# Second cross-attention of a two-layer decoder: where the value products and the next batch's preparation stand among the steps

## What was changed

The units get new places. The next batch's queries come first, at step 0; key blocks at steps 1, 3 and 8; value blocks at steps 1, 2 and 5; the finishing units at steps 2, 4 and 6. The 39 maxima are ordered by key block, not by tile, and stand at steps 3 to 21, one to three a step; before they stood at steps 6 to 19. The unit that turns the maxima into a row moves from step 21 to 22. The bf16 copy of the keys (`narrow`) is made block by block. `weigh` is called in odd steps only, for two steps at a time (those 3 and 2 steps back).

```diff
-        UNITS, MAXIMA, TURN = 51, 11, 50
-        QALL, QT, LAST_V = 3, 4, 8
-        VALUES = {5: 0, 6: 1, 8: 2}
-        TURN_SUMS, TURN_CAT, OUT = 7, 9, 10
+        plan = {0: ["queries four", "queries"], 1: ["keys 0", "values 0"], 2: ["values 1", "sums"],
+                3: ["keys 1"], 4: ["turn cat"], 5: ["values 2"], 6: ["out"], 8: ["keys 2"], 22: ["turn maxima"]}
+        MAXIMA_BY = [0, 0, 0, 1, 3, 4, 6, 8, 9, 12, 14, 16, 19, 21, 23, 25, 27, 30, 32, 34, 37, 39]
+        for i in range(3 * TILES):
+            step = [at for at, by in enumerate(MAXIMA_BY) if by <= i][-1] + 1
+            plan.setdefault(step, []).append(f"maximum {i}")
...
-        plan = {0: [0], 1: [1], 2: [2, 3], 3: [4, 5], 4: [6, TURN_SUMS], 5: [LAST_V, TURN_CAT], 6: [OUT], 21: [TURN]}
-        FIRST, AFTER = 6, 20
-        for i in range(3 * TILES):
-            plan.setdefault(FIRST + i * (AFTER - FIRST) // (3 * TILES), []).append(MAXIMA + i)
...
             def stack_keys(b, u):
 
-                sp.wait_ge(s_ufree, unit(b - 1, QALL))
+                sp.wait_ge(s_ufree, unit(b - 1, LAST_KEYS) + 1)
...
-                    sp.wait_ge(s_unit, unit(b - 1, LAST_V) + 1)
+                    sp.wait_ge(s_unit, unit(b - 1, LAST_KEYS) + 1)
...
-                elif i < TURN:
-                    t_, part = (i - MAXIMA) // 3, (i - MAXIMA) % 3
+                elif i in MAXIMA:
+                    part, t_ = MAXIMA[i] // TILES, MAXIMA[i] % TILES
                     lo, hi = THIRDS[part]
-                    if i == MAXIMA:
-                        pe.wait_ge(s_k16, b + 2)
+                    if t_ == 0:
+                        pe.wait_ge(s_k16, 3 * (b + 1) + part + 1)
+                    if MAXIMA[i] == 0:
                         pe.wait_ge(s_q16, b + 2)
...
                     score(b, u, s)
                     for i in units[first:first + 1]:
                         do(b, 1 - u, i)
-                    if s >= LAG:
-                        weigh(b, u, s - LAG)
-                    elif tail:
-                        weigh(b - 1, 1 - u, NS - LAG + s)
+                    for back in range(LAG + 1, LAG - 1, -1) if s % 2 else ():
+                        if s >= back:
+                            weigh(b, u, s - back)
+                        elif tail:
+                            weigh(b - 1, 1 - u, NS + s - back)
                     for i in units[first + 1:]:
                         do(b, 1 - u, i)
...
-            def narrow(b):
-
-                act.wait_ge(s_ufree, unit(b, QALL))
-                act.wait_ge(s_high, 3 * (b + 2))
-                act.activation(k16[:, :], khigh[:, :].bitcast(F32), ACT.Copy).then_inc(s_k16, 1)
+            def narrow(b, third):
+
+                if not (isinstance(b, int) and b == -1):
+                    act.wait_ge(s_ufree, unit(b, 0))
+                act.wait_ge(s_high, 3 * (b + 1) + third + 1)
+                lo, hi = THIRDS[third]
+                act.activation(k16[:, lo:hi], khigh[:, lo:hi].bitcast(F32), ACT.Copy).then_inc(s_k16, 1)
...
-                    if prep and s < 3:
-                        keep_high(b, s)
-                    if prep and s == 2:
+                    if prep and s == 0:
                         keep_high_queries(b)
-                        narrow(b)
...
+                    for third in range(3):
+                        i = place[f"keys {third}"]
+                        if prep and i in plan.get(s, []):
+                            keep_high(b, third)
+                        if prep and i in plan.get(s - 1, []):
+                            narrow(b, third)
```

More of the change, by code:

```diff
@@ L1921, in cross_attention_1 @@
         s_half = n.sem("c1_s_half")
-        UNITS, MAXIMA, TURN = 51, 11, 50
-        QALL, QT, LAST_V = 3, 4, 8
-        VALUES = {5: 0, 6: 1, 8: 2}
-        TURN_SUMS, TURN_CAT, OUT = 7, 9, 10
+        plan = {0: ["queries four", "queries"], 1: ["keys 0", "values 0"], 2: ["values 1", "sums"],
[4 more added lines that the diff above has]
+            plan.setdefault(step, []).append(f"maximum {i}")
+        names = [name for s in range(NS) for name in plan.get(s, [])]
+        place = {name: i for i, name in enumerate(names)}
+        plan = {s: [place[name] for name in plan[s]] for s in plan}
+        UNITS = len(names)
+        QALL, QT, TURN = place["queries four"], place["queries"], place["turn maxima"]
+        KEYS = {place[f"keys {j}"]: j for j in range(3)}
+        VALUES = {place[f"values {j}"]: j for j in range(3)}
+        MAXIMA = {place[f"maximum {j}"]: j for j in range(3 * TILES)}
+        LAST_KEYS, LAST_MAXIMUM = place["keys 2"], place[f"maximum {3 * TILES - 1}"]
+        TURN_SUMS, TURN_CAT, OUT = place["sums"], place["turn cat"], place["out"]
         TAIL = [TURN_SUMS, TURN_CAT, OUT]
@@ L1940, in counts @@
                 return 1
-            return {TURN_SUMS - 1: 2, LAST_V: 3}.get(i, 1)
-        plan = {0: [0], 1: [1], 2: [2, 3], 3: [4, 5], 4: [6, TURN_SUMS], 5: [LAST_V, TURN_CAT], 6: [OUT], 21: [TURN]}
-        FIRST, AFTER = 6, 20
-        for i in range(3 * TILES):
-            plan.setdefault(FIRST + i * (AFTER - FIRST) // (3 * TILES), []).append(MAXIMA + i)
+            return 2 if i + 1 in TAIL else 1
         first_plan = [i for i in range(UNITS) if i not in TAIL]
@@ L2015, in do @@
                 bank = i % SLOTS
-                if i < 3:
-                    lo, hi = THIRDS[i]
+                if i in KEYS:
+                    lo, hi = THIRDS[KEYS[i]]
                     t = pe.matmul(aux[:, bank, 0:hi - lo], k["wk2"][:, :], ctxT[u][:, lo:hi], start=True, stop=True)
@@ L2116, in _, with keep_high @@
         def _(act):
-            def keep_high(b, i):
-                if i == 0 and not (isinstance(b, int) and b == -1):
+            def keep_high(b, third):
+                if third == 0 and not (isinstance(b, int) and b == -1):
                     act.wait_ge(s_stack, 12 * 16 * (b + 1))
-                    act.wait_ge(s_k16, b + 1)
-                lo, hi = THIRDS[i]
+                    act.wait_ge(s_k16, 3 * (b + 1))
+                lo, hi = THIRDS[third]
+                i = place[f"keys {third}"]
                 act.wait_ge(s_unit, unit(b, i) + 1)
@@ L2147, in batch @@
                                        ACT.Exp).then_inc(s_exp, 1)
-                    if prep and s < 3:
-                        keep_high(b, s)
-                    if prep and s == 2:
+                    if prep and s == 0:
                         keep_high_queries(b)
-                        narrow(b)
-            for i in range(3):
-                keep_high(-1, i)
+                    for third in range(3):
+                        i = place[f"keys {third}"]
+                        if prep and i in plan.get(s, []):
+                            keep_high(b, third)
+                        if prep and i in plan.get(s - 1, []):
+                            narrow(b, third)
             keep_high_queries(-1)
-            narrow(-1)
+            for third in range(3):
+                keep_high(-1, third)
+                narrow(-1, third)
             batches(act, batch)
@@ L2211, in take @@
                 j = b + 1
-                if i < 3:
-                    lo, hi = THIRDS[i]
-                    dve.wait_ge(s_high, 3 * j + i + 1)
+                if i in KEYS:
+                    lo, hi = THIRDS[KEYS[i]]
+                    dve.wait_ge(s_high, 3 * j + KEYS[i] + 1)
                     dve.scalar_tensor_tensor(out=klow[:, lo:hi], in0=bank[:, 0:hi - lo], scalar=k["bk2"][:, 0:1],
                                              in1=khigh[:, lo:hi].bitcast(F32), op0=ALU.add,
-                                             op1=ALU.subtract).then_inc(s_ufree, 1)
+                                             op1=ALU.subtract).then_inc(s_ufree, counts(b, i))
                 elif i == QALL:
@@ L2258, in take @@
                     dve.tensor_reduce(mx[0:m, t_, part:part + 1], bank[0:m, 0:hi - lo], AX_X,
-                                      ALU.max).then_inc(s_ufree, 1)
-                    if i == TURN - 1:
+                                      ALU.max).then_inc(s_ufree, counts(b, i))
+                    if i == LAST_MAXIMUM:
                         dve.wait_ge(s_ufree, unit(b, i) + 1)
```

## The computation

```python
def _L1_xattn_ref(x_to, x_from, Wq, bq, Wk, bk, Wv, bv, Wo, bo):
    q = jnp.einsum('btf,hfd->bhtd', x_to, Wq) + bq[None, :, None, :]
    k = jnp.einsum('bsf,hfd->bhsd', x_from, Wk) + bk[None, :, None, :]
    v = jnp.einsum('bsf,hfd->bhsd', x_from, Wv) + bv[None, :, None, :]
    scores = jnp.einsum('bhtd,bhsd->bhts', q, k) / jnp.sqrt(jnp.float32(DH))
    attn = jax.nn.softmax(scores, axis=-1)
    out = jnp.einsum('bhts,bhsd->bhtd', attn, v)
    concat = jnp.transpose(out, (0, 2, 1, 3)).reshape(out.shape[0], out.shape[2], H * DH)
    return concat @ Wo.T + bo
```

## The kernel as it stood

| | |
|---|---|
| median of three runs | 2690.88 us |
| the profiled execution: time, span of its core | 2690.65 us, 2688.9 us |
| mean granted TensorE clock | 0.952 |
| TensorE matmuls (PE) busy | 2544.2 us, 95% of the span |
| weight loads (PEld) busy | 1805.1 us, 67% |
| VectorE (DVE) busy | 1683.0 us, 63% |
| ScalarE (ACT) busy | 1346.2 us, 50% |

### Its profile

How to read it: one execution, slowest core, us unless ns; L and a number is a source line. 1 busy time by engine, 2 the same in 40 slices (tenths; PEclk the granted TensorE clock), 3 DMA queues, 4 the chain that set the end, 5 groups by cost and what they waited for, 6 DMA issues and landing times. The chain is left out here.

```text
span 2688.9 us, 43379 instructions
## 1 busy us (share of the span) xinstructions
PE 2544.2 (95%) x13772; PEld 1805.1 (67%) x13772; DVE 1683.0 (63%) x3282; ACT 1346.2 (50%) x2306; POOL 953.8 (35%) x569
## 2 busy tenths in 40 slices
PE   8889999999999999999999979769999999999898
PEld 8767777777777777777777768544454544544676
DVE  5756665666666556666566568876767767674422
ACT  0345544554455445554454456414566565656554
POOL 1035555545554555455555612121121211211111
PEclk6699999999999999999999979868999999999899
DMA  3020000000000000000000000023232322311000
GB/s 97 1 92 23 1 23 23 22 0 23 22 23 0 22 23 22 5 18 22 23 11 0 1 0 1 0 82 102 69 89 55 78 65 68 88 44 34 1 4 9
DMA packets 24810, 86.39 MB, mean 32 GB/s; under 512 B 8233, under 2 KB 10726, under 8 KB 24070
## 3 DMA queue, kind: packets, MB, share of 16 engines
q1 hardware_dynamic: 24250, 84.98, 12.2%
q10 hardware_dynamic: 432, 0.07, 0.0%
HBM read 48.61 MB, written 0.82 MB: 18 GB/s over the span
## 5 line engine op out<-in xcount | busy, mean ns | idle before, releaser
L975 POOL TENSOR_TENSOR acc<-acc,p 120x800 f32<-120x800 f32 (+1 forms) x320 | 607.4, 1898 | 535.9 <-ACT p L913 527.7
L826 PE MATMUL pvb<-p,ctxN 120*128 120x400 f32 (+1 forms) x1536 | 582.2, 501 | 4.2 <-DVE oraw L1065 3.1
L1052 DVE TENSOR_TENSOR p<-ring,krs 120x800 f32<-120x800 f32 (+1 forms) x384 | 378.4, 987 | 267.2 <-PE ring L816 240.3
L892 ACT ACTIVATE sq<-knb 120x512 f32<-120x512 f32 (+1 forms) x368 | 219.9, 597 | 549.1 <-PE knb L748 333.9
L2146 ACT ACTIVATE c_p<-c_ring 120x400 f32<-120x400 f32 (+1 forms) x768 | 344.6, 501 | 270.9 <-PE c_ring L2068 270.9
L913 ACT ACTIVATE p<-p,bias 120x800 f32<-120x800 f32 (+1 forms) x384 | 366.9, 957 | 152.9 <-DVE p L1052 151.6
L826 PEld LDWEIGHTS pvb<-p,ctxN 120*128 120x128 f32 (+1 forms) x1536 | 289.0, 189 | 149.6 <-ACT p L913 4.8
L2258 DVE TENSOR_REDUCE c_mx<-c_aux 128x1 f32<-128x480 f32 (+3 forms) x624 | 358.2, 646 | 3.8 <-PE c_aux L2050 0.9
L814 PE MATMUL ring<-qp_high,ctx_high 128*120 128x400 f32 (+1 forms) x768 | 336.7, 438 | 8.1 <-DVE p L1052 8.1
L2068 PE MATMUL c_ring<-c_qstack,c_kstack 97*120 97x400 f32 (+1 forms) x768 | 251.0, 408 | 24.2 <-ACT c_p L2146 16.8
L816 PE MATMUL ring<-qp_high,ctx_low 128*120 128x400 f32 (+1 forms) x768 | 264.8, 345 | 0.0
(11 more groups left out here) (288 smaller groups left out, 3939.1 us busy)
## 6 DMA issues: line engine op xcount, KB each, us to landing
c_kstack<-c_khigh SPq DMA_DIRECT2D x128, 180.5 KB, 3.8
ctx_in<-in_ctxT SPq DMA_DIRECT2D x16, 722.0 KB, 4.2
c_ctxT<-in_ctxT SPq DMA_DIRECT2D x16, 722.0 KB, 4.1
c_kstack<-c_klow SPq DMA_DIRECT2D x64, 180.5 KB, 3.7
ctxN<-in_ctxN SPq DMA_DIRECT2D x16, 720.0 KB
w_up<-in_w_up SPq DMA_DIRECT2D x2, 2048.0 KB
w_down<-in_w_down SPq DMA_DIRECT2D x1, 2048.0 KB
w_down<-in_w_down SPq DMA_DIRECT2D x1, 1024.0 KB
```

Source lines behind the costliest of these rows:

```text
L826: t = pe.matmul(pvb[:, a, 0:4 * L], ctxN[u][0:rows(c), c, :], p[s % 4][0:rows(c), a * 4 * L:(a + 1) * 4 * L], start=(c == 0), stop=(c == C ...
L975: pool.tensor_tensor(acc[half][0:r, :], acc[half][0:r, :], p[s % 4][0:r, :], ALU.add).then_inc(s_acc, 1)
L1052: dve.tensor_tensor(p[s % 4][0:r, :].rearrange("p (a h l) -> p a h l", a=2, h=4), ring[0:r, 2 * (i % 2):2 * (i % 2) + 2, 0:4 * L].rearrang ...
```

## Expected

VectorE's maxima were taken to bound steps 6 to 19; spread out, a batch takes 29.3 + 7.3 + 2.0 + 0.7 = 39.3 us, 2.7 less, times 15: 40 us less, 2651 us, range 2626 to 2686.

## Measured

Run time went up by 0.91%.

The changed kernel takes 2716.06 us in the median of four runs (2712.77 to 2723.53), the kernel before 2691.76 us. The ratio is 1.0091, 95% interval 1.007 to 1.0112: slower by 0.9%, about 24 us. The forecast was 2651 us.

The account below looks back on a forecast made before the run.

Parts of the forecast that it names:

- the forecast's 1.22 us: Step without preparation: loop of scores, exponential and three score banks takes 1.22 us; two maxima, 1.15 us of VectorE, fit under it.
- VectorE sets the pace of steps 6 to 19: Steps 6 to 19 of a batch: VectorE reduces without pause, 0.576 us per maximum, 22.5 us for 39; TensorE waits 118.1 us.
- The pairing is neutral: Value products in odd steps: fewer switches between kinds of product, but odd steps outlast 1.22 us; taken as no net change.
- A batch takes 39.3 us: Each of 15 preparing batches: 29.3 us of steps plus 7.3, 2.0 and 0.7, which is 2.7 us less than now.
- 9 x 1.22 + 7.3: Early steps of a batch: preparation in steps 0 to 5 costs 7.3 us above plain steps, TensorE's own work, which stays.
- 13 x 1.22 + 2.0: Later steps of a batch: plain steps, plus 2.0 us because four steps hold three maxima at 1.73 us each.
- The row leaves later, 0.7 us of waiting: Between batches: row of maxima leaves at step 22, so its transfer may show, at most 1.22 us, taken as 0.7.
- The strongest way to the other side: Odd steps 1.9 us, even 1.4: 46.9 us a batch, 2765 us at worst, milder 2706; chance of slower 0.11.

Follow-up runs that it names:

- filled seams: Changed kernel with extra unread products in the last batch's even steps, plus six before each batch's first scores: 2692.8 us, ratio 1.0 against the kernel before.

## Looking back

### Why the prediction was wrong

The forecast was 40 us less, 2651 us; measured were 24 us more, 2716 us against 2692. The main cause of the measured slowdown is the calling of the value products in pairs. With the pairs alone, and all units at their old places, the kernel took 2713.7 us (ratio 1.0083, interval 1.006 to 1.0106). With the new places alone it took 2693.4 us (ratio 1.0023, 0.9994 to 1.0052), no difference. That the forecast gain of 40 us did not come either has a second cause: at full clock a batch took 41.4 to 41.8 us, not 39.3, because a step with two maxima costs more than the forecast's 1.22 us.

Point by point:

- *VectorE sets the pace of steps 6 to 19, so spreading the maxima should free time.* This was right as a reading: TensorE's wait for maxima fell from 101.1 to 73.5 us over the same stretch of batches. Little of it reached the end. With the new places and single products a batch at full clock took 41.4 us against 42.0, some 9 us in 15 batches. About 4.5 us of that went into the opening, where the first scores waited 7.1 us for their row instead of 2.6, a cost that the forecast put at nothing; and 4.8 us went into three batches whose clock fell.
- *The pairing is neutral.* This step failed. It left the clock out, though the forecast itself said that odd steps would be longer and even ones could not shrink; and at full clock the pairs cost 0.5 us a batch, 41.8 against 41.4. The Trainium skill ("TensorEngine Tiling (Array Packing)", section "Key Properties") says that a change of tiling mode drains TensorE. The 0.21 us saved by a pair is in line with that, though no run here isolates the drain. Time saved on an engine that then waits is idle time.
- *A batch takes 39.3 us.* At full clock it took 41.8 us with pairs and 41.4 with single products. For a batch with pairs, by start times of scores, against the forecast's terms:

| steps | forecast, us | with pairs | single, new places |
|---|---|---|---|
| 0 to 8 | 9 x 1.22 + 7.3 = 18.3 | 16.7 | 17.9 |
| 9 to 21 | 13 x 1.22 + 2.0 = 17.9 | 20.9 | 19.3 |
| 22, 23 | 2 x 1.22 + 0.7 = 3.1 | 4.2 | 4.2 |

  The mis-sized term is steps 9 to 21. The forecast took a step with two maxima to be 1.22 us, the loop of scores and exponential, since VectorE needs only 1.15 us for two maxima. It left out TensorE's own products for them. Measured were 1.37 us with single products, with no idle gap of TensorE in the step, and 1.30 and 1.64 us in turn with pairs, 2.94 for two. Step 9 alone took 2.6 us with pairs, with TensorE waiting 0.73 us there for the low part of the third key block to be read out of its bank. Steps 22 and 23, with the seam behind them, were taken 1.1 us too short.
- *The row leaves later, 0.7 us of waiting.* Measured were 1.5 us, besides 0.5 us for VectorE's last maximum. Yet moving the row a step back did not help (2713.5 us): the wait moved to step 21, where TensorE stood 0.97 us for VectorE, and the clock still fell.
- *The strongest way to the other side* named long odd steps, 1.9 us beside even ones of 1.4. At full clock the odd ones took 1.63 to 1.91 us in steps 11 to 21, mostly 1.63, and the even ones 1.30. It came out slower by another way, through the clock, which no chance had been given.

What stays open: with pairs only in the batches that prepare another, the kernel took 2708.2 us with runs from 2699 to 2722 us, and with the new places and single products runs lay between 2685 and 2721 us. Only one execution of each was traced, so which falls of the clock make up these spreads isn't known. Single products together with filled seams were not tried. That the first row's transfer takes longer because of the loads issued ahead of it is what the times suggest; no run moved those loads.

### What to carry to other kernels

A TensorE that is busy for most of a stretch but waits a little in each step can lose its clock when its work is thinned or bunched (here both came with the pairs, and the runs don't separate them). Before work is bunched or saved, read the granted clock of the stretches with the least slack, such as a last round that has no next one to prepare. A slowdown that shows as longer records of the same instructions is tested cheaply by filling the idle time with products nobody reads. And when maxima or other side work is spread out, the price of a step is what a neighbouring step of the same content takes in the trace (1.30 to 1.32 us in the kernel before for two maxima, 1.37 with the new places), not what the emptiest step takes (1.22). Look at the opening too: what is made later for every batch is made later for the first one, where nothing hides it (6.85 us of waiting here instead of 2.63).

### What the runs showed of the hardware

- With value products in pairs at the old places, the granted clock went to half after 16.3 us of the last batch with no idle gap above 0.65 us, TensorE busy for 80%. In the kernel before it stayed full through the whole of that batch, at 88%. Once low, it stayed low for the 20.6 us that were left of the batch (clock 0.50), although TensorE was then busy for 17.34 us of them by the records, since slower products fill more of the time. In the changed kernel's last batch it fell, came back for a few steps, and fell again (mean clock 0.59).
- 24 extra bf16 products of 480 columns, about 0.2 us each, put into a stretch made it 11.1 us shorter (43.34 to 32.23 us).
- The same seam, in batches that were alike to 0.05 us, lost 1.6 us in one batch and nothing in the next, over and over (41.8 and 43.4 us in turn). A single batch of a trace doesn't show such a loss; all of them have to be measured.
